# One transfer a feed-forward matrix, later casts, single context rows, and activations in PSUM

## The edit

- The context's transposed rows 128 to 191 are loaded once, with a transfer of their own for each block. One copy writes them in two slots (YB and YE, lower half); the difference goes to the upper half of YB. The passes over YB and YE change places, and z's third part is laid out to suit, so that VectorE makes two differences of z and not three.
- Each feed-forward matrix is a transfer with its own semaphore, in the order in which the matrices are split.
- On ScalarE one weight cast stands ahead of tile 1's probability casts, not two.
- z's products run over the first half of q for all three parts, then over the second; three filler matmuls ahead of them are dropped.
- The activations of all units but the last are written to the PSUM bank of the unit's gate product, in place of a buffer in SBUF. A gate product waits for the low part of the unit two before it, whose bank it takes.
- The shared sum stands ahead of the next low part of h; unit 0's activation is cast a unit earlier; tile 0's low router product stands ahead of the first up product.

```diff
-PASSES = ((A, Y), (A_LO, Y), (A, Y_LO), (B, YB), (E, YE))
-ONE_HI, ONE_LO = 64, 96
+PASSES = ((A, Y), (A_LO, Y), (A, Y_LO), (E, YE), (B, YB))
+ONE_LO, ONE_HI = 64, 96
...
+        def activations(r, k):
+            if k == UNITS - 1:
+                return aa
+            bank = G_BANKS[(UNITS * r + k) % 2]
+            return ps[:, bank, 0:C * TOK].rearrange("p (c n) -> p c n", c=C)
...
-                sp.dma_start(y_raw[:, 2 * lo:2 * hi], ctxT[:, 2 * lo:2 * hi]).then_inc(ld_y[b], 16)
+                sp.dma_start(y_raw[:, 2 * lo:lo + hi], ctxT[:, lo:hi]).then_inc(ld_y[b], 16)
+                sp.dma_start(y_raw[0:DR, lo + hi:2 * hi], ctxB[:, lo:hi]).then_inc(ld_yb[b], 16)
...
-            sp.dma_start(w_raw[0][:], w_ffn[:, 0:WMATS[0] * MAT]).then_inc(ld_w[0], 16)
+            def weights(s, m):
+                first = (sum(WMATS[:s]) + m) * MAT
+                sp.dma_start(w_raw[s][:, mat(m)], w_ffn[:, first:first + MAT]).then_inc(ld_w[s][m], 16)
+            for s, m in SPLIT_ORDER[:2]:
+                weights(s, m)
...
-            for s in range(1, WSETS):
-                if s == LATE_SETS[0]:
+            for s, m in SPLIT_ORDER[2:]:
+                if (s, m) == (LATE_SETS[0], 0):
                     sp.wait_ge(s_mm, TILES * len(SB))
-                sp.dma_start(w_raw[s][:], w_ffn[:, first:first + WMATS[s] * MAT]).then_inc(ld_w[s], 16)
+                weights(s, m)
...
-                nc.scalar.copy(yk[:, Y:YB + 1, lo:hi], raw_block(b)).then_inc(y_hi[b], 1)
+                nc.scalar.copy(yk[:, Y, lo:hi], raw_block(b)[:, 0]).then_inc(y_hi[b], 1)
+                act.wait_ge(ld_yb[b], 16)
+                nc.scalar.copy(yk[0:DR, YB::2, lo:hi], raw_block(b)[0:DR, 1:2].broadcast_to([DR, 2, hi - lo])).then_inc(y_hi[b], 1)
...
-            sets_high(0, 2)
+            sets_high(0, 1)
             probs_high(1, 0)
...
-            sets_high(2, 3)
+            sets_high(1, 3)
...
-            keys_low(B, slice(DR, P), B)
-            dve.wait_ge(one_rows, 1)
+            keys_low(E, slice(0, ONE_LO + 1), E)
             context_low_b(0)
-            keys_low(E, slice(ONE_LO, ONE_LO + 1), E)
...
-                if k != SHARED[0]:
-                    wait(dve, a_dve, C * (m - 1))
+                if k == UNITS - 1:
+                    wait(dve, a_pool, r)
                 for c in range(C):
-                    dve.wait_ge(g_act, C * n + c + 1)
-                    dst = as0[:, c, :] if k == SHARED[0] else aa[:, m % 2, c, :]
+                    dve.wait_ge(g_act, C * n + (c + 1 if k in (SHARED[0], UNITS - 1) else C))
+                    dst = as0[:, c, :] if k == SHARED[0] else activations(r, k)[:, c, :]
...
                     if k == SHARED[1]:
+                        shared_sum(r)
                         h_low(r, k + 2)
-                        shared_sum(r)
                         route(r)
...
-            keep_warm(WARM_GAP, SCORE[0][3])
-
             pe.wait_ge(ld_wa[1], 16)
-            for part in (A, B, E):
-                for c in range(C):
-                    pe.wait_ge(q_act if c == 0 else q_dve, 1)
+            for c in range(C):
+                pe.wait_ge(q_act if c == 0 else q_dve, 1)
+                for part in (A, B, E):
...
-                wait(pe, g_act, C * (n - 1))
+                if n >= 2:
+                    round_, unit = divmod(n - 2, UNITS)
+                    if unit in (SHARED[0], UNITS - 1):
+                        pe.wait_ge(g_act, C * (n - 1))
+                    else:
+                        pe.wait_ge(a_dve, C * down_index(round_, unit) + C)
```

More of the change, by code:

```diff
@@ L135, in wait, with build @@
         eng.wait_ge(sem, value)
-def build(nc, x, ctxT, ctx, w_att, b_o, w_ffn, cols, rows, w_router, b_down, norm_rows, out):
+def build(nc, x, ctxT, ctxB, ctx, w_att, b_o, w_ffn, cols, rows, w_router, b_down, norm_rows, out):
     with ExitStack() as stack:
@@ L248, in build @@
         sg = sb("sg", [P, 2, C, TOK])
-        aa = sb("aa", [P, 2, C, TOK])
+        aa = sb("aa", [P, C, TOK])
         as0 = sb("as0", [P, C, TOK])
@@ L278, in build @@
         ld_y = [sem(f"ld_y{b}") for b in range(len(SB))]
+        ld_yb = [sem(f"ld_yb{b}") for b in range(len(SB))]
         ld_yn = [sem(f"ld_yn{h}") for h in range(2)]
-        ld_w = [sem(f"ld_w{s}") for s in range(WSETS)]
+        ld_w = [[sem(f"ld_w{s}_{m}") for m in range(WMATS[s])] for s in range(WSETS)]
         out_done = sem("out_done")
@@ L284, in build @@
             "zeroed", "ident_done", "warm_done", "pads_done", "tri_done", "half_done", "one_rows", "twos", "small_hi", "small_lo"))
-        y_lo, ye_lo, yn_split_hi, yn_split_lo = (sem(n) for n in ("y_lo", "ye_lo", "yn_split_hi", "yn_split_lo"))
+        y_lo, yb_lo, yn_split_hi, yn_split_lo = (sem(n) for n in ("y_lo", "yb_lo", "yn_split_hi", "yn_split_lo"))
         y_hi = [sem(f"y_hi{b}") for b in range(len(SB))]
@@ L362, in _ @@
             sp.wait_ge(zeroed, 3)
-            sp.dma_start(bo_rows[ONE_HI:ONE_HI + 1, D:C * D], b_o).then_inc(ld_bo, 16)
+            sp.dma_start(bo_rows[DR:DR + 1, D:C * D], b_o).then_inc(ld_bo, 16)
             sp.dma_start(rowp[:], rows.broadcast_to([P, NROW])).then_inc(ld_rows, 16)
-            sp.dma_start(w_raw[0][:], w_ffn[:, 0:WMATS[0] * MAT]).then_inc(ld_w[0], 16)
+            def weights(s, m):
[3 more added lines that the diff above has]
+                weights(s, m)
             sp.dma_start(wr_raw[:], w_router).then_inc(ld_small, 16)
@@ L370, in _ @@
                 sp.dma_start(bd_raw[p0:p0 + 1, :], b_down[NE:NE + 1, :]).then_inc(ld_small, 16)
-            first = WMATS[0] * MAT
-            for s in range(1, WSETS):
-                if s == LATE_SETS[0]:
+            for s, m in SPLIT_ORDER[2:]:
+                if (s, m) == (LATE_SETS[0], 0):
                     sp.wait_ge(s_mm, TILES * len(SB))
-                sp.dma_start(w_raw[s][:], w_ffn[:, first:first + WMATS[s] * MAT]).then_inc(ld_w[s], 16)
-                first += WMATS[s] * MAT
+                weights(s, m)
             sp.dma_start(w_rows[:], norm_rows.broadcast_to([P, ROUNDS * D])).then_inc(ld_norm, 16)
@@ L413, in _ @@
                 pool.wait_ge(ld_y[b], 16)
-                nc.gpsimd.tensor_copy(yk[:, Y:YB + 1, lo:hi], raw_block(b)).then_inc(y_hi[b], 1)
+                nc.gpsimd.tensor_copy(yk[:, Y, lo:hi], raw_block(b)[:, 0]).then_inc(y_hi[b], 1)
+                pool.wait_ge(ld_yb[b], 16)
+                nc.gpsimd.tensor_copy(yk[0:DR, YB::2, lo:hi], raw_block(b)[0:DR, 1:2].broadcast_to([DR, 2, hi - lo])).then_inc(y_hi[b], 1)
             pool.wait_ge(zeroed, 6)
@@ L462, in _ @@
                 pool.wait_ge(a_act, C * m + 1)
-                nc.gpsimd.tensor_tensor(a_lo[:, m % 3, 0], aa[:, m % 2, 0], f(a_hi[:, m % 3, 0]), ALU.subtract).then_inc(a_pool, 1)
+                nc.gpsimd.tensor_tensor(a_lo[:, m % 3, 0], aa[:, 0], f(a_hi[:, m % 3, 0]), ALU.subtract).then_inc(a_pool, 1)
                 for t in range(TILES):
@@ L480, in set_high @@
             def set_high(s, m):
-                act.wait_ge(ld_w[s], 16)
+                act.wait_ge(ld_w[s][m], 16)
                 nc.scalar.copy(w_hi[s][:, mat(m)], w_raw[s][:, mat(m)]).then_inc(w_split_hi[s], 1)
@@ L581, in activated_high @@
                         act.wait_ge(a_mul, C * n + c + 1)
-                        nc.scalar.copy(a_hi[:, m % 3, c], aa[:, m % 2, c]).then_inc(a_act, 1)
+                        nc.scalar.copy(a_hi[:, m % 3, c], aa[:, c]).then_inc(a_act, 1)
                 else:
@@ L587, in activated_high @@
                         act.wait_ge(a_mul, C * n + C)
-                    nc.scalar.copy(a_hi[:, m % 3], aa[:, m % 2]).then_inc(a_act, C)
+                    nc.scalar.copy(a_hi[:, m % 3], activations(r, k)).then_inc(a_act, C)
             def squares(r, t):
@@ L612, in _ @@
                         after_up(r, k + 1)
-                    if k == SHARED[1]:
+                    if k == SHARED[0]:
                         activated_high(r, 0)
@@ L647, in context_low_b @@
                 lo, hi = SB[b]
-                nc.vector.tensor_tensor(yk[0:DR, YE, lo:hi], raw_block(b)[0:DR, 1], f(yk[0:DR, YB, lo:hi]),
-                                        ALU.subtract).then_inc(ye_lo, 1)
+                dve.wait_ge(y_hi[b], 2)
+                nc.vector.tensor_tensor(yk[DR:P, YB, lo:hi], raw_block(b)[0:DR, 1], f(yk[0:DR, YB, lo:hi]),
+                                        ALU.subtract).then_inc(yb_lo, 1)
             for t in range(TILES):
@@ L806, in shared_sum @@
                 dve.wait_ge(a_mul, C * (UNITS * r + SHARED[1]) + C)
-                m = down_index(r, SHARED[1])
-                nc.vector.tensor_tensor(aa[:, m % 2], aa[:, m % 2], as0[:], ALU.add).then_inc(a_sum, 1)
+                nc.vector.tensor_tensor(activations(r, SHARED[1]), activations(r, SHARED[1]), as0[:], ALU.add).then_inc(a_sum, 1)
             def activated_low(r, k):
@@ L813, in activated_low @@
                 dve.wait_ge(a_act, C * m + C)
```

(22 more changed lines are left out.)

## The computation

```python
q = LN(x) @ Wq + bq;  k = y @ Wk + bk;  v = y @ Wv + bv      # y: 1601 keys x 192, x: 2048 x 256
x = x + tanh(g_xattn) * ((softmax(q @ k.T / sqrt(32)) @ v) @ Wo + bo)
xf = LN(x)
for j in range(2):                                           # two rounds
    gate = xf @ router_W[j] + router_b[j]
    sel = top2(gate + gate_bias[j]);  weights = softmax(gate where sel)
    h = xf @ Wup + bup;  h = silu(h @ Wg + bg) * h           # 6 experts, all of them computed
    combined = sum(weights * (h @ Wdown + bdown))
    s = (the same for two shared units, which share Wg and Wdown)
    xf = rms_norm(xf + combined + s) * norm_w[j]
out = x + tanh(g_ffn) * xf
```

## Baseline

| | before |
|---|---|
| time, median of 3 runs | 122.97 us (121.76 to 123.58) |
| the profiled execution's own time | 122.31 us |
| its span, slowest core (core 6) | 120.5 us |
| its spans, all cores | 115.6 to 120.5 us |
| PE, DVE, ACT, POOL busy (core 6) | 91%, 72%, 57%, 41% |
| DMA packets, bytes | 4,917, 10.79 MB |
| DMA rate from 6 to 36 us, in slices of the span | 256 to 360 GB/s |
| a weight set of three matrices / of four | 768 KB / 1,024 KB |
| the transposed context, before | three transfers of 400 KB, one of 402 KB |
| weight casts on ScalarE (128x512), subtractions on GpSimd | 624 ns, 1,340 ns each, 22 of each |

### Profiler output for the unedited kernel

The page is one execution under the profiler, slowest core; times in us unless marked ns, Lnnn a source line. Parts: engine busy times, 40 slices in busy tenths (PEclk is TensorE's granted clock), DMA queues, the critical chain, the costliest instruction groups (busy, mean ns, idle before and its releaser), DMA issues.

```text
span 120.5 us, 2311 instructions; the slowest of 8 cores (115.6 to 120.5 us)
## 1 busy us (share of the span) xinstructions
PE 110.0 (91%) x819; PEld 106.1 (88%) x819; DVE 87.3 (72%) x216; ACT 68.3 (57%) x152; POOL 48.9 (41%) x60
## 2 busy tenths in 40 slices
PE   6979996759999999999999999999999999999940
PEld 6968894659998889999999999979999999999930
DVE  0531599986677854976998878952986899579892
ACT  4011392099758976789476686243368665544530
POOL 7535009960807799999714443330000000000220
PEclk9999999999999999999999999999999999999999
DMA  3999999999990000000000000000000000000002
GB/s 91 247 256 296 305 321 313 313 290 360 339 303 24 3 8 0 0 0 5 0 0 0 0 5 0 0 3 0 0 5 0 0 0 5 0 0 3 0 0 87
DMA packets 4917, 10.79 MB, mean 90 GB/s; under 512 B 789, under 2 KB 2730, under 8 KB 4778
## 3 DMA queue, kind: packets, MB, share of 16 engines
q1 hardware_dynamic: 4762, 10.63, 28.8%
q10 hardware_dynamic: 144, 0.02, 0.1%
HBM read 10.39 MB, written 0.26 MB: 88 GB/s over the span
## 4 chain that ended last, share of the span: by engine, by line
PE 74%; DVE 13%; ACT 4%; DMA 3%; issue 2%; POOL 1%; POOLq 1%; DVEq 0%; ACTq 0%
PE ps L945 52%; PE ps L965 5%; DVE yk L648 4%; PE ps L1059 4%; DMA x_in<-x 3%; PE ps L1046 3%; PE ps L985 2%; PE ps L1063 2%; DVE bmax L679 2%; DVE yk L644 2%; PE ps L1006 1%; PE ps L1093 1%; ACT prob L505 1%; DVE zt L663 1%; DVE acc L890 1%
## 5 line engine op out<-in xcount | busy, mean ns | idle before, releaser
L443 POOL TENSOR_TENSOR w_lo<-w_raw,w_hi 128x512 fp32r<-128x512 f32 x22 | 29.0, 1340 | 18.4 <-ACT w_hi L482 18.4
L789 DVE SCALAR_TENSOR_TENSOR h_lo<-ps,colp,h_hi 128x256 fp32r<-128x256 f32 x32 | 14.0, 478 | 10.5 <-ACT h_hi L563 10.4
L563 ACT ACTIVATE h_hi<-ps,colp 128x256 fp32r<-128x256 f32 x32 | 13.5, 474 | 7.5 <-PE ps L945 7.3
L945 PE MATMUL ps<-xT_hi,w_hi 128*128 128x256 f32 x64 | 17.0, 288 | 0.3 <-ACT xT_hi L551 0.2
L571 ACT ACTIVATE sg<-ps,colp 128x256 f32<-128x256 f32 x32 | 13.5, 474 | 6.1 <-PE ps L945 6.0
L945 PE MATMUL ps<-h_hi,w_hi 128*128 128x256 f32 x64 | 16.7, 284 | 0.0
L945 PE MATMUL ps<-xT_hi,w_lo 128*128 128x256 f32 x64 | 16.7, 282 | 0.0
L945 PE MATMUL ps<-h_hi,w_lo 128*128 128x256 f32 x64 | 16.5, 280 | 0.0
L463 POOL TENSOR_TENSOR a_lo<-aa,a_hi 128x256 fp32r<-128x256 f32 x2 | 1.5, 740 | 33.4 <-ACT a_hi L582 33.4
L945 PE MATMUL ps<-w_hi,a_hi 128*128 128x256 f32 x56 | 14.5, 280 | 0.0
L945 PE MATMUL ps<-w_lo,a_hi 128*128 128x256 f32 x56 | 14.4, 280 | 0.0
(11 more groups left out here) (142 smaller groups left out, 244.3 us busy)
## 6 DMA issues: line engine op xcount, KB each, us to landing
w_raw<-w_ffn SPq DMA_DIRECT2D x6, 768.0 KB, 11.1
y_raw<-ctxT SPq DMA_DIRECT2D x3, 400.0 KB, 8.4
w_raw<-w_ffn SPq DMA_DIRECT2D x1, 1024.0 KB, 8.5
wa<-w_att SPq DMA_DIRECT2D x3, 256.0 KB, 8.4
yn_raw<-ctx SPq DMA_DIRECT2D x1, 672.0 KB, 11.5
yn_raw<-ctx SPq DMA_DIRECT2D x1, 576.0 KB, 11.8
y_raw<-ctxT SPq DMA_DIRECT2D x1, 402.0 KB, 10.3
wa<-w_att SPq DMA_DIRECT2D x1, 320.0 KB, 5.8
```

Of the source, the lines that this page charges most:

```text
L443: nc.gpsimd.tensor_tensor(w_lo[s][:, mat(m)], w_raw[s][:, mat(m)], f(w_hi[s][:, mat(m)]), ALU.subtract).then_inc(w_split_lo[s], 1)
L563: nc.scalar.activation(h_hi[:, n % 2, c, :], ps[:, H_BANKS[n % 3], c * TOK:c * TOK + TOK], ACT.Identity, bias=colp[:, BU + C * k + c:BU + ...
L789: nc.vector.scalar_tensor_tensor(out=h_lo[:, n % 2, c, :], in0=ps[:, H_BANKS[n % 3], c * TOK:c * TOK + TOK], scalar=colp[:, BU + C * k + c ...
L945: last = nc.tensor.matmul(dst, left, right, start=(start and i == 0), stop=(stop and i == len(pairs) - 1))
```

## Forecast, written ahead of the run

The front had slack, while the feed-forward part kept TensorE busy without a gap. The slowest core was to go from 120.5 to 115.6 us, less 0.2, plus 0.7, plus 0.7, plus 1.8 above the span: 118.6 us, range 116.8 to 121.2.

## Measured

The kernel now needs 8.7% more time.

| | before | after |
|---|---|---|
| time, median of 6 runs each on one chip | 123.24 us (121.68 to 129.54) | 132.16 us (131.9 to 134.26) |
| ratio of the runs near each kernel's fastest, 95% interval | | 1.0872 (1.082 to 1.0924) |
| span of the slowest core, profiled execution | 120.5 us | 130.3 us |
| PE, DVE, ACT, POOL busy, slowest core | 91%, 72%, 57%, 41% | 92%, 67%, 53%, 37% |
| DMA | 10.79 MB in 4,917 packets | 10.38 MB in 7,397 packets |

The kernel is 8.7% slower by this ratio, and 7.2% by the medians of all six runs. Each of the seven recorded runs of the changed kernel has two to six cores whose mean clock is 0.81 to 0.83, always whole pairs of neighbours (0 and 1, 2 and 3, 4 and 5, 6 and 7), in six different sets; so none of its runs can be set aside as disturbed.

What follows compares the result with a forecast made beforehand.

Steps and rivals of the forecast that it cites:

- 0.2 us of gain by z's new order: Ahead of the scores: running z's products in the new order was to save 0.2 us.
- GpSimd should start just behind it: Front: GpSimd's row difference was to start after VectorE's last context difference, removing 2.9 us of path on core 6.
- the strongest way to the other side: GpSimd collides with VectorE on every core (2.9 us) and the gate wait costs 1 us a round: 123.0 us.
- The forecast's gain at the weight casts: Front, cores like core 5: ScalarE's weight wait no longer delays tile 1's probability casts, for which TensorE waited: 2.5 us gained.
- The lead of the first weight matrix: Front: 256 KB asked for instead of 1,792 KB, after 400 KB less context, at some 300 GB/s: over 3 us.
- The feed-forward part costs about what was said: Feed-forward part: gate waits of 0.5 us a round, less the earlier shared sum's gain, cost 0.7 us for both rounds.
- The pause: Feed-forward part: unit 4's gate product must wait for the low part of the shared activation, 0.5 us a round.
- a forecast of 116.8 us for the slowest: Slowest core's span: from 120.5 us to about 115.6 us, less 0.2, plus 0.7, plus 0.7 for spread between cores.

## Afterwards

### Why the prediction was wrong

The forecast was 118.6 us from 122.97 us; the kernel took 132.16 us, on the other side of no change. Two steps failed, and one cause makes most of it.

**The main cause, a term that the sum did not have: the granted clock.** Leaving out the three fillers ahead of z, together with z's new order, lets q's products, z's products and the scores run on with no fillers and no pause between them, and then one or more pairs of cores fall from a clock of 1.00 to 0.81 at about 12 us and stay there to the end (seven recorded runs of seven). With the three fillers alone put back the changed kernel took 123.64 us instead of 132.16 us, and no core in ten runs fell. The kernel before with only these two edits took 130.35 us, with a fallen pair in nine runs of nine; with the fillers' absence alone it took 121.2 us, with z's order alone 124.45 us, and no pair fell in four runs of each. For this part of the change the forecast had only 0.2 us of gain by z's new order. The fillers' removal had no term in it, and neither had TensorE's clock, which it put at no change without a reason. What such a loss is worth shows in the profiled execution: of two cores that both had the overlap told below, core 3 took 119.9 us and core 4 took 130.3 us, 10.4 us more. The feed-forward part, which keeps TensorE busy, pays most of it: 84.4 us on core 4 (45.9 to 130.3 us) beside 76.5 us on core 0 (40.2 to 116.7 us).

What in this stretch the chip reacts to is not settled. Three kernels with a break (fillers or a pause) somewhere in it, namely the changed kernel with fillers ahead of z, the kernel before without fillers, and the kernel before with z's new order, never fell in 18 runs. The changed kernel with fillers between z and the scores, and that with fillers ahead of z and GpSimd held back, each fell in one run of four. So a break makes the fall rare, not impossible. These last two ran on another chip than the other three, and up to the scores the one with GpSimd held back has the order of work of the kernel that didn't fall in ten runs; whether chip, chance or GpSimd makes the difference is open. Time is a rival to the break that no run parts from it: in the two kernels that fell in every run the scores start 4.30 us after q's first product on most cores, in the others 4.56 to 4.85 us after it. The Trainium skill (TensorE: Matmul & The Clock Gate, "Seeing it yourself") tells of a limiter of peak current that takes TensorE to 13/16 of its clock and holds it there while the load lasts.
**The second failed step: "GpSimd should start just behind it".** The forecast held that GpSimd's first row difference would start behind VectorE's last context difference, because VectorE has one key difference less (0.43 us) and ScalarE about 1 us of copies more ahead of GpSimd's rows. The overlap of the two was the strongest way to the other side that it named, and it was priced well (2.9 us; measured 2.74 us, 3.31 for 0.57) but taken as unlikely. It happened on five cores of eight in the changed kernel and on eight of eight once the fillers were back, by leads of 0.03 to 0.44 us. Both halves of the step failed. On core 1 of the kernel before, GpSimd came 1.09 us behind:

```profile
16.37 0.56 DVE L648 TENSOR_TENSOR yk<-y_raw,yk 64x402 fp32r<-64x402 f32 x1
...
17.46 5.70 POOL L423 TENSOR_TENSOR yn<-yn_raw,yn 128x1344 fp32r<-128x1344 f32 x2 [4.87 <-ACT yn L478]
```

In the changed kernel VectorE came to this difference 0.79 us later (17.16 us on core 1), although it had one difference less to make: its context differences began 0.61 us apart where they had begun 0.48 us apart, and no row here says why. GpSimd came at 17.50 us, so that its distance shrank from 1.09 to 0.34 us on this core. ScalarE's extra copies mostly filled a wait that it had had for the transfer of the rows (1.13 us on core 1). So it cast the rows no later, and on cores 0, 2, 4 and 7 0.4 to 1.7 us earlier than before.

On the path the overlap cost about its length: cores 2, 3 and 7 took 119.6 to 120.1 us beside 116.7 and 116.9 us of cores 0 and 1, which didn't have it. TensorE waits 2.2 us for it (core 7), and its clock then stands at 0.50 from 22 to 24 us, its lower level of 1.2 GHz:

```profile
18.00:20.00 2.00, 0.33 (x2) 0.00 (x0) 2.00 (x1) 0.27 (x1) 2.00 (x2) 1.00 0.96 232
20.00:22.00 2.00, 1.50 (x5) 1.49 (x6) 1.97 (x5) 0.00 (x0) 2.00 (x2) 0.72 1.04 345
22.00:24.00 2.00, 2.00 (x7) 1.66 (x6) 1.93 (x7) 1.10 (x1) 1.85 (x5) 0.50 0.98 274
24.00:26.00 2.00, 1.82 (x15) 1.63 (x15) 1.66 (x6) 1.92 (x7) 0.92 (x2) 0.92 0.95 262
```

This short stretch costs nothing that the spans show (core 3 kept 1.00 and took 119.9 us, core 7 took 119.6 us). With the fillers back, though, three cores stayed at 0.50 until 28 us or later and took 121.5 to 121.9 us, where the other five took 120.0 to 120.1 us. With GpSimd made to wait for VectorE (and the fillers back) the time was 119.1 to 120.8 us in three runs of four. The Trainium skill (SBUF — State Buffer, "Who interferes with whom") says that a VectorE instruction with two inputs in SBUF contends with a GpSimd instruction that reads SBUF. The trace agrees: the context difference has both inputs in SBUF and took 3.3 us beside GpSimd's, while the maxima, read from PSUM while GpSimd still ran, kept their 0.5 us each (four in 2.02 us).

**What held.** The forecast's gain at the weight casts came: they no longer hold up tile 1, and TensorE's waits of 1.7 to 2.5 us for the probability casts on three cores before are gone on all. (The lead of the first weight matrix, put at over 3 us, is 6.5 us by the forecast's own figures, 1,936 KB less at 300 GB/s; nothing hangs on it.) The feed-forward part costs about what was said: from its first up product to the end core 0 takes 76.5 us after, core 1 took 76.0 us before, so 0.5 us for both rounds, forecast 0.7 us. The two are different cores of two kernels, so this is a rough measure. The pause stands in another place, though: in the second round TensorE's weight load stops for 0.28 us, until 87.16 us, for the low part of unit 0 (86.42 to 87.10 us), ahead of unit 2's gate product and not ahead of unit 4's. With the fillers back and GpSimd made to wait, the profiled spans are 116.6 to 117.4 us for a forecast of 116.8 us for the slowest; but that is another kernel than the one forecast. The gains were outweighed by 8.5 us of clock (132.16 less 123.64 us) and by the overlap with its stretches at 0.50: 4.5 us, as 123.64 less 119.17 us on two chips or as 121.9 less 117.4 us between the slowest profiled cores, and 3.9 us by the two ratios to before.

### What to carry to other kernels

Treat filler matmuls and small waits at the front of a dense kernel on all cores as possibly part of what holds the clock: before taking them out, look at whether the products around them will then run on unbroken, and test the edits together, as each alone can be harmless. Read the granted clock of every core in every run, not only the mean of the profiled one; the feed-forward part here, bound by TensorE, took 10% longer at 0.81 (84.4 us for 76.5 us). And when two engines pass each other by less than half a microsecond, order them with a semaphore rather than by a sum of durations: GpSimd starting 0.66 us behind VectorE, and not 0.43 us ahead of it, bought 2.66 us at the first exponential.

### What the runs showed of the hardware

- The granted clock has a third level besides the two of 1.2 and 2.4 GHz: 0.81, taken on within 0.2 us and held for over 110 us. In all 18 recorded runs that showed it, over four kernels, both cores of a neighbouring pair had it. On core 5 it fell between 12.0 and 12.1 us, its scores having started at 11.97 us; on core 4 between 11.8 and 11.9 us of its own time, z's products still running. Whether this was one moment for both can't be told, since each core's times count from its own start.
- All eight cores at dense work, with TensorE busy for 91% of the slowest core's span, were not enough for it: the kernel before shows it in none of 20 runs with recorded clocks.
- Two edits that each left the clock alone in four runs brought it down together in nine runs of nine.
- 0.81 costs less than it says: in 10 us of the feed-forward part the changed kernel's slow core shows 11% fewer matmuls, not 19%.
- The lower level of 1.2 GHz was taken after the same wait of TensorE on some cores and not on others (core 7 and core 3 of the changed kernel, waits of 2.2 and 2.1 us), and it lasted until 28 us or later on three cores of the kernel with the fillers back.
- Whether leaving out fillers gains by itself is open. Without them, and with z's old order, the median was 121.2 us for 122.97 us over four runs, with ranges that overlap. The scores start no earlier by it (4.69 us after q's first product, and 4.69 to 4.70 us before), and no row here explains a gain.
